# Reordering loads, casts and a scaling step in a fused gated-recurrence and quantized-FFN kernel

**Trace summary.** The page is one execution under the profiler, slowest core; times in us unless marked ns, Lnnn a source line. Parts: engine busy times, 40 slices in busy tenths (PEclk is TensorE's granted clock), DMA queues, the critical chain, the costliest instruction groups (busy, mean ns, idle before and its releaser), DMA issues.

```text
span 905.0 us, 17513 instructions; the slowest of 8 cores (896.2 to 905.0 us)
## 1 busy us (share of the span) xinstructions
PE 848.7 (94%) x5867; PEld 446.6 (49%) x5944; DVE 404.7 (45%) x765; ACT 360.6 (40%) x604; POOL 258.1 (29%) x309
## 2 busy tenths in 40 slices
PE   3989789999999999997899899999999999999996
PEld 2636346666666666664344344444444444444442
DVE  5212578888888887776732543000420013200133
ACT  2338345757565656665343110431104411143101
POOL 3336523333333333222200064200432005310041
PEclk9999899999999999999899999999999999999999
DMA  8999988877877776699989932400123002110011
GB/s 258 324 318 302 217 178 210 208 208 188 214 203 206 210 178 180 211 285 249 299 281 309 319 95 93 93 1 1 66 75 93 1 1 93 47 47 1 1 71 46
DMA packets 84162, 144.33 MB, mean 159 GB/s; under 512 B 48458, under 2 KB 48714, under 8 KB 82924
## 3 DMA queue, kind: packets, MB, share of 16 engines
q1 hardware_dynamic: 84012, 143.07, 56.0%
q0 software_dynamic: 64, 0.13, 0.1%
HBM read 98.75 MB, written 33.69 MB: 146 GB/s over the span
## 4 chain that ended last, share of the span: by engine, by line
PE 71%; DMA 16%; DVE 4%; issue 4%; SPq 2%; POOL 1%; ACT 1%; DVEq 0%; POOLq 0%; ACTq 0%
PE pb L773 24%; PE up L741 12%; PE pb L628 9%; PE pb L613 8%; PE op L741 6%; DMA q2i<-q 5%; PE pb L599 5%; PE up L658 2%; DMA wsb<-Wo 2%; DMA xr<-x 2%; DMA w_d<-dqw 2%; DMA wsb<-WxT 2%; DMA wsb<-Wr 2%; DMA wsa<-Wk 1%; PE up L642 1%
## 5 line engine op out<-in xcount | busy, mean ns | idle before, releaser
L773 PE MATMUL pb<-fw,fh 128*128 128x512 bf16 x1003 | 220.9, 379 | 3.4 <-DVE fw L953 2.4
L773 PEld LDWEIGHTS pb<-fw,fh 128*128 128x128 bf16 x1024 | 100.1, 98 | 123.5 <-issue 3.2
L741 PE MATMUL up<-fxn,fw 128*128 128x512 bf16 x651 | 149.5, 379 | 0.7
L1010 DVE SCALAR_TENSOR_TENSOR ft<-pb,ft 128x512 f32<-128x512 f32 x32 | 22.1, 690 | 233.5 <-PE pb L773 229.3
L741 PEld LDWEIGHTS up<-fxn,fw 128*128 128x128 bf16 x664 | 65.0, 98 | 78.3
L1168 ACT ACTIVATE fh<-up,colt 128x512 bf16<-128x512 f32 x83 | 57.0, 687 | 101.9 <-PE up L741 101.9
L1184 ACT ACTIVATE fo<-ft,rs 128x1024 f32<-128x1024 f32 (+1 forms) x17 | 20.1, 1187 | 184.2 <-POOL rs L1300 184.2
L741 PE MATMUL op<-fxn,fw 128*128 128x512 bf16 x322 | 76.8, 379 | 0.3
L1290 POOL TENSOR_SCALAR rs<-mv 128x1 f32<-128x1 f32 x16 | 3.6, 227 | 238.1 <-DVE mv L1020 238.0
L613 PE MATMUL pb<-wM,xn_fm 128*128 128x512 bf16 x241 | 61.4, 388 | 7.8 <-DVE xr L918 5.8
L943 DVE SCALAR_TENSOR_TENSOR dqw<-dqi,sc 128x1024 bf16<-128x1024 int32 x48 | 57.4, 1215 | 15.1 <-DMA w_d<-dqw 15.1
(11 more groups left out here) (109 smaller groups left out, 1087.2 us busy)
## 6 DMA issues: line engine op xcount, KB each, us to landing
dqi<-q SPq DMA_DIRECT2D x58, 512.0 KB, 6.7
w_d<-dqw SPq DMA_DIRECT2D x48, 256.0 KB, 4.3
xr<-x SPq DMA_DIRECT2D x16, 512.0 KB, 5.4
u_d<-xr SPq DMA_DIRECT2D x16, 512.0 KB, 7.6
fw<-w_d SPq DMA_DIRECT2D x4, 2048.0 KB, 13.8
fu<-u_d SPq DMA_DIRECT2D x16, 512.0 KB, 4.3
out<-fo SPq DMA_DIRECT2D x15, 512.0 KB, 2.9
xb<-x SPq DMA_DIRECT2D x14, 512.0 KB, 4.9
```

What stands on the lines that cost most here:

```text
L741: ins = e.matmul(bank, fw1[:, c0:c0 + 128], fx[:, 512 * k:512 * (k + 1)], start=(k == 0), stop=(k == KSL - 1), skip_group_check=True)
L773: ins = e.matmul(pb[i % 4], fh[:, 512 * k + 128 * j:512 * k + 128 * (j + 1)], fw2[:, D * k + 512 * hf:D * k + 512 * (hf + 1)], start=(k == ...
L1010: e.scalar_tensor_tensor(out=tl, in0=pb[i % 4], scalar=0.5, op0=ALU.mult, in1=tl, op1=ALU.add).then_inc(s_t, 1)
```

**Starting point.**

| | before |
|---|---|
| time, median of 3 runs | 908.1 us (905.86 to 910.68) |
| the profiled execution's own time | 906.55 us |
| its span, slowest core | 905.0 us (cores: 896.2 to 905.0) |
| TensorE (PE) matmul busy | 848.7 us, 94% of the span |
| VectorE (DVE), ScalarE (ACT), GpSimd (POOL) busy | 404.7, 360.6, 258.1 us |
| mean granted clock of TensorE | 0.984 to 0.990 of full speed |
| DMA engines, mean busy share, 385 to 520 us | about nine tenths |
| a load of 2 MB into fw1/fw2, median from issue to landing | 13.8 us |

**Reference program.**

```python
# attention: 16 heads of 64, LN = layer norm
xn = LN(LN(x)) * ln_g + ln_b
w = sigmoid(xn @ Wx @ Ww + bw);  k = xn @ Wk;  v = xn @ Wv;  r = sigmoid(xn @ Wr)
def step(state, inp):                                  # over the tokens
    kt, vt, wt, rt = inp
    state = (1.0 - wt)[..., None] * state + kt[..., None] * vt[..., None, :]
    return (state, jnp.einsum('bhd,bhde->bhe', rt, state))
u = x + LN(outs @ Wo)
# feed-forward: H = 1024, F = 4096, groups of 128 rows
w1 = (fc1_q - 128) * fc1_scales;  w2 = (fc2_q - 128) * fc2_scales
h = LN(u) * ln_gamma + ln_beta
z = silu(h @ w1 + fc1_bias) @ w2 + fc2_bias
out = u + LN(u + 0.5 * z)
```

**Modification.** The four loads of w1 are issued by ScalarE's program, at the beginning of slots 13, 14 and 15 and in the middle of slot 15, and no longer by SyncE's. The first load of xr is issued ahead of the two scale tables, as soon as its memory is free; the load of a later x chunk goes behind it. GpSimd makes both halves of slot 0's rt0 ahead of the last four casts of Wo, where it made the first half alone. In slot 14 VectorE scales the first feed-forward group's input ahead of the last dequantizations and the state update, and no longer behind them.

```diff
--- before.py
+++ after.py
@@ -362,38 +362,31 @@
         for n in range(24, 32):
             wb_load(n)
         k_transpose(e, 0)
+        e.wait_ge(s_cp, 28)
+        xr_load(e, 0)
         e.wait_ge(d_scl, 32)
         e.dma_start(out=sc1[:, :], in_=s1b_d.unsqueeze(1).broadcast_to(
             [8, 16, 4096])).then_inc(d_sc, 16)
         e.dma_start(out=sc2[:, :], in_=s2b_d.unsqueeze(1).broadcast_to(
             [32, 4, D])).then_inc(d_sc, 16)
         for s in range(NCH):
-            if s + 6 < NCH:
-                x_load(s + 6)
             for c in XT[s]:
                 if s:
                     xn_transpose(e, c)
             if s == 0:
                 e.wait_ge(s_cp, 32)
-            if s >= 3:
-                e.wait_ge(d_u[s % 3], 16 * (s // 3))
-            e.dma_start(out=xr[s % 3][:, :],
-                        in_=x[L * s:L * (s + 1), :]).then_inc(d_xr[s % 3], 16)
-            if s == 0:
                 for t in range(3):
                     dq_load(e, t)
-            if s == 13:
-                e.wait_ge(s_mm["K"], 32)
-                w1_load(e, 0)
+            else:
+                xr_load(e, s)
+            if s + 6 < NCH:
+                x_load(s + 6)
             if s == 14:
                 e.wait_ge(s_mm["R"], 32)
                 e.wait_ge(s_mm["V"], 28)
                 e.wait_ge(d_n[0], 16 * 2)
                 e.wait_ge(d_n[1], 16 * 2)
                 fx_load(e, 0)
-            if s == 15:
-                e.wait_ge(s_mm["Z"], 32)
-                w1_load(e, 2)
             if 0 < s < NCH - 1:
                 k_transpose(e, s)
             for t in DQ[s][:1]:
@@ -402,9 +395,13 @@
                 attn_stores(e, s - 2)
             for t in DQ[s][1:]:
                 dq_store(e, t)
-            if s == 14:
-                w1_load(e, 1)
         sync_ffn(e)
+
+    def xr_load(e, s):
+        if s >= 3:
+            e.wait_ge(d_u[s % 3], 16 * (s // 3))
+        e.dma_start(out=xr[s % 3][:, :],
+                    in_=x[L * s:L * (s + 1), :]).then_inc(d_xr[s % 3], 16)
 
     def xn_transpose(e, c):
         p, t0 = c // 2, 128 * (c % 2)
@@ -463,8 +460,6 @@
                     in_=u_d[L * c:L * (c + 1), :]).then_inc(d_mi[c % 3], 16)
 
     def sync_ffn(e):
-        e.wait_ge(s_mm["V"], 32)
-        w1_load(e, 3)
         attn_stores(e, NCH - 2)
         for m in range(NQ2):
             q2_load(e, m)
@@ -983,12 +978,12 @@
         fill(4)
         vector_pe(e, s, 1)
         fill(5)
+        if s == NCH - 2:
+            vector_fx(e, 0)
         dequant(1)
         dequant(3)
         if s + 1 < NCH:
             vector_state(e, s)
-        if s == NCH - 2:
-            vector_fx(e, 0)
 
     def vector_fx(e, g):
         e.wait_ge(d_fx[g % 2], 16 * (g // 2 + 1))
@@ -1128,6 +1123,15 @@
             for blk in FILL[s][i]:
                 scalar_block(e, blk)
 
+        if s == 13:
+            e.wait_ge(s_mm["K"], 32)
+            w1_load(e, 0)
+        if s == 14:
+            e.wait_ge(s_mm["R"], 32)
+            w1_load(e, 1)
+        if s == 15:
+            e.wait_ge(s_mm["Z"], 32)
+            w1_load(e, 2)
         for sl in range(2):
             scalar_E(e, s, sl)
         for blk in LEAD[s]:
@@ -1141,6 +1145,9 @@
         scalar_E(e, s, 6)
         scalar_E(e, s, 7)
         fill(2)
+        if s == 15:
+            e.wait_ge(s_mm["V"], 32)
+            w1_load(e, 3)
         if s:
             scalar_x2(e, s - 1)
         fill(3)
@@ -1203,6 +1210,7 @@
                           in_=wsb[n % NRB][:, :]).then_inc(s_cp, 1)
             if n == NW0:
                 gpsimd_r0(e, 0, 0)
+                gpsimd_r0(e, 0, 1)
         for s in range(NCH):
             if 0 < s and s + 4 < NCH:
                 gpsimd_xn(e, s + 4)
@@ -1212,7 +1220,7 @@
                 gpsimd_r0(e, s, 0)
             if s:
                 gpsimd_ln3(e, s - 1)
-            gpsimd_r0(e, s, 1)
+                gpsimd_r0(e, s, 1)
             if s + 1 < NCH:
                 e.wait_ge(s_S, s)
                 if s:
```

**After the run.** The edit cost 0.89% of the run time.

The changed kernel takes 917.1 us (median of nine runs) against 907.9 for the kernel before, a ratio of 1.0089 (95% interval 1.0063 to 1.0115): slower by 0.9%, some 8 us. In the profiled execution the slowest core spans 912.2 us instead of 905.0.

What follows compares the result with a forecast made beforehand. TensorE was taken to set the end, busy 848.7 of 905.0 us. Gains of 2.63 + 3.00 + 1.67 = 7.3 us, less about 1.3 us taken back, gave 902 us, range 896.5 to 909.

Steps and rivals of the forecast that it cites:

- no gain of their own: w1 loads on ScalarE's queue: 2 MB moves some 25 us earlier, DMA engines already about 90% busy; no gain.
- The slower case that the prediction named: w1 load delays transposed group input; VectorE stalls most of 13.8 us before its dequantizations; about 914 us; slower 0.10.
- The start: Start of the slots: two TensorE waits and a half-speed block shortened, together 7.3 us, about 1.3 us taken back.
- a wait for rt0: Slot 0: TensorE's wait for rt0's second half goes, made ahead of Wo's last casts; 2.63 us.
- a wait for xr: Slot 1: TensorE's 4.39 us wait for the first xr shrinks to 1.39 us; gain 3.00 us.
- the half-speed block: Slot 1: eight matmuls behind the xr wait take 1.89 us instead of 3.56; gain 1.67 us.
- The mis-sized term: Start: scale tables and first dequantization land behind xr, VectorE may wait; about 1.3 us taken back, an estimate.
- The scaling: Slot 14: scaling earlier brings nothing; its 2.67 us delay the store's chain, slot 15's 3.62 us xr wait stays.

**Why the prediction was wrong.**

The prediction was 902 us, faster by 0.7%; the kernel became slower by 0.9%, 917 us, an outcome that had been given a chance of 0.10.

**The main cause: two loads of 2 MB moved into a stretch where urgent transfers need the DMA engines.** In the kernel before, w1's second and third load (2 MB each of the first feed-forward weights) stood in SyncE's program at the end of slot 14 and the beginning of slot 15, behind the transposed group input, the transposed keys and the slot's stores of dequantized weight tiles; a slot is the work on one chunk of 128 tokens. On ScalarE's queue they went out as soon as ScalarE's program came to them, at about 410 and 428 us on the slowest core, where on the slowest core of the kernel before both had left at about 436. On the slowest core a store of a dequantized tile then took 10.9 us to land instead of 3.9 (6.7 to 11.0 on the eight cores, before 3.9 to 5.5). The transposed input of the first feed-forward group took 15.0 to 19.5 us instead of 11.4 to 12.4, and on four of the cores the transposed keys took 6.8 to 11.4 us instead of 3.9 to 5.2. From slot 14's O block (the output projection) to the first block of the feed-forward network (the first F block) TensorE took 42.1 us instead of 32.6. With the loads on the same queue of ScalarE but issued at about their old times, the kernel took 903.7 us, 0.35% under the kernel before (ratio 0.9948 to 0.9982), and the stretch 32.0 us; with them back in SyncE's program it took 906.8 us. The second load sent early by itself made the first F block 4.6 us later and the third by itself 6.4 us, 11.0 together, against 10.1 for the change.

**The step that failed: the w1 loads as "no gain of their own", and no loss.** The prediction saw that the DMA engines were about 90% busy where the loads would go, counted one load of 2 MB that moves by some 25 us, and took the move as neither gain nor loss. The second load did move by 26 us; the third, which it didn't count, moved by 8 us and cost more. In this stretch 2 MB more was not neutral: the smaller transfers issued beside it landed later, and what counts is who waits for them. On four of the cores, the slowest among them, it was the two-deep buffer of dequantized tiles: VectorE's next dequantization waits for the store of the tile two before it (7.32 and 3.13 us on the slowest core), in program order ahead of the state update and of u, and the release of TensorE's bank comes behind those. On the other four TensorE itself waited 6.5 to 11.5 us for the transposed keys. The slower case that the prediction named, about 914 us, had the right collision but put it into the wrong wait: for the transposed group input VectorE waited only 0.9 to 3.5 us.

The Trainium skill states in "DMA: Bandwidth & Descriptors", section "Queues, rings and completion order", that each DMA engine serves the queues that have work in turn, a packet at a time. By that rule a large load on ScalarE's queue takes turns with SyncE's small stores from the moment of its issue, and doesn't queue up behind them. The trace agrees as far as it goes: from 410 to 445 us the two queues had 61.1% and 41.4% of the engines' time, and a 256 KB store took 10.9 us; that the turns go by packets no run here shows. The Trainium skill's "Trainium Kernel Development and Optimization", section "Key Constraints", adds that issuing from several engines saves only the sequencer's issue time; whether it brought more than that here, the runs don't tell (see the open points below).

**The start was right in its mechanism, but its terms missed both ways, and too little was given back.** The forecast gain was 7.3 us: 2.63 for a wait for rt0 (an input of slot 0's products, made by GpSimd), 3.00 for most of a wait for xr (the residual input), 1.67 for the half-speed block behind that wait; 1.3 us of it were given back. Behind that block the changed kernel was 8.6 us ahead (means of the cores). That this is near the sum is in part luck, since the terms did not come out singly. The wait for rt0 was 1.6 us in the mean of the cores, not the 2.63 of the core that was read, and a wait of 1.4 us for VectorE took its place on seven cores, so slot 1's O block started only 1.1 us sooner. The wait for xr was 5.1 us in the mean and went altogether, where 1.39 us were expected to stay. The mis-sized term is the 1.3 us given back: by slot 14 only 2.5 us of the lead were left, so it was 6.1. With the start's two parts alone it was 5.9 (9.2 us, then 3.3), and the time was 905.0 us (ratio 0.9957 to 1.0002), at most a small gain.

Two waits of VectorE took it back, which xr's wait had hidden: for its first tile to dequantize (3.97 us on the slowest core), which the prediction named, and for the transposed x (3.37 us), which it didn't. They reached TensorE as waits of 3.34 and 1.95 us, and behind them TensorE ran at a granted clock of about 0.5 for a while: one block took 3.52 us instead of 1.92, and slot 2's O block 5.12 instead of 3.40. That O block alone cost 1.0 us in the mean of the cores (4.4 instead of 3.4) and 1.7 with the start alone (5.1). From slot 3 to slot 14 the lead no longer changed.

**The scaling was right.** It was put down as worth nothing, because it only shifts the last dequantization's wait for a store. With w1's loads on SyncE's queue, the first F block starts at 437.2 us with the scaling in its new place and in its old one (906.8 and 905.0 us, with overlapping intervals); with the loads early, putting the scaling back to its old place did not help (915.6 us).

**What stays open.** The kernel with late loads on ScalarE's queue is the only one whose interval (0.9948 to 0.9982) lies wholly on the side of a gain. Whether ScalarE's queue by itself brings some of it can't be told: the interval of the kernel with the loads on SyncE's queue, 0.9974 to 1.0012, overlaps its own. The fourth load, which the change also sent sooner, was not tried alone. Up to the first F block the other two leave it no loss to explain. Another 1.1 us were lost between that block and the first w2 matmul (64.8 us instead of 63.7), and with the second or the third load alone early that stretch took 63.9 and 64.0 us; whether the fourth load, or the second and third together, cost this 1.1 us is open.

**What to carry to other kernels.**

The program order on one queue worked here as a priority too: on another queue the bulk loads overtook the small transfers that they used to stand behind. So before moving a load, list what is in flight where it would now start and who waits for that. When a load isn't wanted for a while yet and the DMA engines are nine tenths busy, issue it late: with w1's loads sent later from the same queue the whole loss was gone. And when the wait to be removed is a DMA's in a stretch with a backlog, look up the next waits behind it, and TensorE's clock behind those: here they took back 6.1 of 8.6 us.

**What the runs showed of the hardware.**

In the changed kernel's profiled execution, about a microsecond in the order of issue went with what a transposition beside a 2 MB load cost. On the four cores where the keys' transposition on SyncE's queue was issued 1.1 us or more before the load on ScalarE's, it landed in 3.1 to 4.1 us; on the four where the two were within 0.8 us, in 6.8 to 11.4 us. The kernel with early loads and the scaling in its old place shows the same: issued 0.9 us or more ahead of the load, the transposition landed in 3.1 to 3.3 us; issued 0.6 us ahead of it or later than it, in 7.8 to 9.6 us. In both executions the cores with the slow keys are also those on which the transposed group input had landed last (17.4 us or more, and 18.5 or more, against at most 15.9 and 17.1), so whether the order of issue decides is not shown; it was not tested by itself.

The issue of the group input's transposition also kept SyncE's program busy for longer, 15.2 us with the second w1 load alone beside it instead of 8.0 in the kernel before (means of the cores), so that everything behind it in that program was late as well.
